# A four-layer model on eight cores: each layer in one block, bf16 increments in the recurrence, expert work ahead of the heads

## The chip, the cores and the metric

The kernel runs on the 8 NeuronCores of one Trainium2 chip. Each core computes one sequence of the batch, 512 tokens of 128 features, through all four layers; the cores exchange nothing. The metric is the device time in microseconds (us) of the slowest core.

## What is computed

Cut from the reference. Every layer adds (something like attention) x silu(something like a feed-forward net) to x.

```python
x = x + L0_attn(ln(x)) * silu(L0_ffn(ln(x)))      # and likewise layers 1, 2, 3
# L0_attn: a recurrence over the tokens, y fed back into its own inputs
def step(carry, inp):
    state, y_prev = carry
    xBC = silu(xBC_t + y_prev @ W_rxbc.T)
    dtr = silu(dt_t + y_prev @ W_rdt.T)
    dt = softplus(dtr + dt_bias); dA = exp(dt * A)
    state = state * dA + dt * x_h * B
    y = (state * C).sum(-1) + D_param * x_h
    g = y * silu(z_t)
    yn = g * rsqrt(mean(g * g) + EPS) * norm_w
    return ((state, yn), yn @ W_out.T)
# L0_ffn: each token goes to the one of 8 experts with the largest x @ centroids.T (128 -> 512 -> 128)
# L1_attn: one causal head. L1_ffn: three cycles of
tf = coupling_net(out)                            # 128 -> 64 -> 32 -> 1, gelu, gelu, gelu, sigmoid
out = out + (0.1 + adaptive_range * (0.7 * gf + 0.3 * tf - 0.5) * 2.0) * twist(out)
# L2_attn: 16 causal heads of 8 features, a slope times the distance as bias
# L2_ffn: 16 experts of 64 hidden features, the 8 best of each token weighted, one shared expert
y = einsum('neh,ehd->ned', silu(g) * u, w_down)
routed = einsum('ned,ne->nd', y, combine)
# L3_attn: 16 heads, a learned position bias times a gate of the token, then out_w
# L3_ffn: 128 -> 512, butterfly, gelu, butterfly, 512 -> 128
```

## The kernel before

Everything is held with features in the 128 partitions and the 512 tokens in columns. A *stage* (L24) is a block of instructions on all engines with its own semaphores; it ends with a clearing of the semaphores and a barrier over all engines. What a stage computes can't begin before the stage ahead of it has ended on every engine.

**Layer 0.** The recurrence is solved as a fixed point: a *sweep* computes y of all 512 tokens from the y of the sweep before, in four chunks of 128 tokens. The program runs START_SWEEPS = 3 sweeps on bf16 weights and then SWEEPS = 5 in fp32, the first one from y = 0. In a sweep TensorE multiplies y with w_rdt (L453) and with w_r (L457, 8 products of 128x512, in fp32 each as two passes, recorded apart). From the first comes dt and its logarithmic decay lda (VectorE, L764). GpSimd (L593) and VectorE (L771) each multiply lda into halves of a mask, "lda_upto"; products with it give the decays (L475). Activations (L644), transposes of x (L446), the chunk states, the products inside a chunk, the norm (L674 to L679) and y (VectorE, L847) follow. In the waits of this loop TensorE has *fill*: units of the 8 experts (L398 up, L406 down), spread over the sweeps by the table FILL, by places in a sweep ("after" is behind the norm's product). Which expert a token takes is found in sweep 0. After the last sweep the change of y is reduced to a flag, and if it is above SETTLED = 2^-13 a branch runs more sweeps; here it is not entered.
Behind the last sweep SyncE issues 16 loads of position bias for layer 3 (load_bias, L1796, 448 KB each).

**Layer 1** has a layernorm, a stage for q, k and v, one for the causal head, one for the global net, then a hardware loop of three times one stage for the coupling cycle (L1069 net, L1071 twist, L1080 and L1082 activations, L1088 to L1095 coupling), then a residual stage.

**Layers 2 and 3** share the stages of 16 heads. A split stage projects q and k and cuts each in three bf16 parts that sum to the fp32 value; SyncE sends the six parts to DRAM (L1244). The gate stage computes shares of experts (layer 2) or the bias' gates (layer 3). SyncE then loads, for each of 4 groups of heads, 3 + 3 stacks of 24 rows (L1262), so that one bf16 product over 72 of 96 rows gives fp32 scores. The heads (64 tiles): scores (L1339), bias and maximum on VectorE (L1441), exp on ScalarE (L1389), transposes (L1347), copies (L1322, L1324), product with v (L1357); then sums turned (L1377) and spread (L1380). Layer 2's expert stage follows: for each pair of experts up-projections (L1586, L1589), the shares spread by a product (L1593) and copied (L1615), two multiplications on VectorE, the down product (L1601). Layer 3 has an out projection stage, a stage of 4 up and 4 down products (L1895 on), and both have a residual stage.

## Time and profile before

| | |
|---|---|
| median of 3 runs | 674.78 us (670.37 to 695.28) |
| the profiled execution | 673.01 us |
| its span on the slowest core, core 2 | 671.2 us (cores 655.2 to 671.2) |
| TensorE busy | 508.6 us (76% of the span) |
| VectorE busy | 364.0 us (54%) |
| ScalarE busy | 327.2 us (49%) |
| GpSimd busy | 149.1 us (22%) |
| mean granted TensorE clock, core 2 | 0.815 of full |

The engines run in parallel, so busy times do not add up to the span. A row of the timeline gives start and length in us, the engine, the line of the kernel, and in brackets how long the engine had been idle and what released it; "PEq" is TensorE's own sequencer, "issue" is a wait for nothing that the profile shows. Rows of one line close together are printed as one, with their count (x8). TensorE's clock is given as a share of its full 2.4 GHz; 0.50 is the 1.2 GHz level.

### The profile page before, as it was taken

The page shows a single profiled execution, that of the slowest core. Times are in us where ns is not written, and L with a number is a line of the kernel's source. Part 1 is how long each engine was busy: PE and PEld are TensorE (multiplying, and loading weights), DVE is VectorE, ACT ScalarE, POOL GpSimd, SP SyncE. Part 2 cuts the span into 40 slices and gives each one's busy share as a digit, 9 for nine tenths or more (in the row PEclk, how much of TensorE's full clock was granted, in tenths as well). Part 3 has the DMA queues.
Part 4 walks back from the last instruction along what each step waited for, and adds up shares of the span by engine and source line. Part 5 has one row for each costly group of instructions (what it writes and reads, how often), then busy time and mean ns, then how long its engine had stood idle before and what let it go on. Part 6 is the DMA issues. An engine that isn't in the chain of part 4 may idle for free. (4 is left out here: it accounts for less than half of the span.)

```text
span 671.2 us, 9712 instructions; the slowest of 8 cores (655.2 to 671.2 us)
## 1 busy us (share of the span) xinstructions
PE 508.6 (76%) x3100; PEld 309.6 (46%) x3100; DVE 364.0 (54%) x980; ACT 327.2 (49%) x772; POOL 149.1 (22%) x153
## 2 busy tenths in 40 slices
PE   4945458899999999995156884379979952699965
PEld 3823223346465656562135663246633331377743
DVE  3957767757364747474012334258822334499931
ACT  5836252533333334343125435379942242499954
POOL 0021463110101111101332001062000010699900
PEclk9766759899899999998567555569977966699987
DMA  5810355000000000004920000211000001210000
GB/s 150 221 55 1 127 175 157 0 1 1 0 1 1 1 0 1 0 1 139 248 57 0 0 0 5 69 79 40 3 1 0 0 0 53 76 62 2 2 1 16
DMA packets 13945, 29.33 MB, mean 44 GB/s; under 512 B 4500, under 2 KB 8548, under 8 KB 13380
## 3 DMA queue, kind: packets, MB, share of 16 engines
q1 hardware_dynamic: 13892, 28.68, 14.1%
q8 instruction: 27, 0.44, 0.3%
q14 instruction: 26, 0.21, 0.1%
HBM read 26.74 MB, written 1.93 MB: 43 GB/s over the span
## 5 line engine op out<-in xcount | busy, mean ns | idle before, releaser
L1389 ACT ACTIVATE l_sc<-l_sc,l_nmax 128x512 f32<-128x512 f32 (+3 forms) x128 | 81.0, 636 | 16.4 <-DVE l_nmax L1441 16.0
L1441 DVE CUSTOM_DVE_ANT_0 l_sc<-bank,l_gb 128x512 f32<-128x512 f32 (+3 forms) x128 | 71.6, 584 | 26.8 <-PE bank L1339 25.2
L1347 PE MATMUL bank<-ident,l_sc 128*128 128x128 f32 x416 | 71.3, 286 | 3.8 <-ACT l_sc L1389 2.9
L1414 POOL TENSOR_TENSOR l_gb<-l_position_bias,l_gate 128x512 f32<-128x512 f32 x56 | 58.1, 1061 | 17.3 <-POOLq L43 11.1
L1347 PEld LDWEIGHTS bank<-ident,l_sc 128*128 128x128 f32 x416 | 50.0, 144 | 25.0 <-ACT l_sc L1389 20.6
L1339 PE MATMUL bank<-k_stack,q_stack 96*128 96x512 bf16 (+3 forms) x128 | 45.2, 365 | 4.0 <-DMA k_stack<-l_parts_dram 4.0
L593 POOL TENSOR_TENSOR l_lda_upto<-l_upto,l_lda 128x512 f32<-128x512 f32 x10 | 10.2, 1039 | 143.5 <-DVE l_lda L764 143.5
L1324 DVE COPY l_PT<-bank 128x512 f32<-128x512 f32 (+3 forms) x64 | 37.6, 587 | 3.6 <-PE bank L1347 3.1
L674 ACT ACTIVATE l_t<-l_g 128x512 f32<-128x512 f32 (+1 forms) x16 | 10.1, 630 | 55.5 <-DVE l_g L842 55.5
L457 PE MATMUL bank<-l_Y,l_w_r 128*128 128x512 f32 x80 | 37.0, 617 | 0.0
L1231 POOL MEMSET l_vm<- 128x2048 f32 x2 | 3.6, 1810 | 135.4 <-POOLq L43 135.4
L1322 ACT ACTIVATE l_PT<-bank 128x512 f32<-128x512 f32 (+3 forms) x64 | 32.0, 500 | 0.2 <-PE bank L1347 0.2
L1357 PE MATMUL bank<-l_PT,l_vm 128*32 128x128 f32 x832 | 29.6, 278 | 1.8 <-DVE l_PT L1324 1.8
L398 PE MATMUL bank<-l_xe,l_position_bias 128*128 128x512 f32 x64 | 30.5, 610 | 0.0
L406 PE MATMUL bank<-l_position_bias 128*128 128x512 f32 x64 | 29.2, 599 | 0.0
L66 PE MATMUL bank<-x,ones_mean 128*128 128x128 f32 x24 | 6.2, 439 | 28.8 <-issue 17.7
L644 ACT ACTIVATE l_act<-l_act 128x512 f32<-128x512 f32 (+1 forms) x28 | 17.2, 628 | 16.6 <-DVE l_act L768 16.5
L1389 ACT ACTIVATION_READ_ACCUMULATOR l_sc<-l_sc,l_nmax 128x1 f32 x128 | 24.5, 192 | 0.0
L1357 PEld LDWEIGHTS bank<-l_PT,l_vm 128*32 128x32 f32 x832 | 20.9, 110 | 7.2 <-ACT l_PT L1322 4.4
L658 ACT ACTIVATE l_decay<-bank 128x512 f32<-128x512 f32 x32 | 18.0, 590 | 12.6 <-PE bank L475 12.6
L457 PEld LDWEIGHTS bank<-l_Y,l_w_r 128*128 128x128 f32 x80 | 15.4, 198 | 17.6 <-issue 17.6
L820 DVE TENSOR_TENSOR l_GM<-l_decay,l_Gm 128x512 f32<-128x512 f32 (+1 forms) x32 | 23.3, 729 | 0.0
(379 smaller groups left out, 1092.8 us busy)
## 6 DMA issues: line engine op xcount, KB each, us to landing
l_position_bias<-l_bias_rows_dram SPq DMA_DIRECT2D x16, 448.0 KB, 12.2
l_position_bias<-in_w SPq DMA_DIRECT2D x2, 2048.0 KB
q_stack<-l_parts_dram SPq DMA_DIRECT2D x24, 96.0 KB
k_stack<-l_parts_dram SPq DMA_DIRECT2D x24, 96.0 KB
l_xe<-moe_pick SPq DMA_DIRECT2D x1, 2048.0 KB, 8.9
l_position_bias<-moe_coef SPq DMA_DIRECT2D x1, 2048.0 KB, 9.2
l_parts_dram<-l_parts SPq DMA_DIRECT2D x12, 128.0 KB
w_l_wg<-in_l_wg SPq DMA_DIRECT2D x1, 576.0 KB, 6.0
```

What stands on the lines that cost most here:

```text
L398: pe.matmul(bank[:, :], w["w1"][:, e, f * P:(f + 1) * P], w["xe"][:, e, :], start=(e == 0), stop=False)
L406: last = pe.matmul(ps[UP_BANKS[e % 2]][:, :], w["w2"][:, e, f, :], w["h"][:, f, :], start=(f == 0), stop=(f == FT - 1))
L457: last = pe.matmul(ps[n][:, :], w_r[:, h, p * P:(p + 1) * P], Y[:, h, 0:TOK], start=(h == 0), stop=(h == 1))
L820: dve.tensor_tensor(GM[:, c, :, :], decay[:, c, :, :], Gm[:, c, :][:, None, :].to_broadcast([P, NHM, P]), ALU.mult).then_inc(s["GM_done"], 1)
L1322: engine.activation(dst, src, ACT.Copy).then_inc(s["act_copied"], 1)
L1324: engine.tensor_copy(dst, src).then_inc(s[copier(n) + "_copied"], 1)
L1339: pe.matmul(ps[sc_bank[n % NBUF]][:, 0:width(n)], stacks[0][:, g, c, i * P:(i + 1) * P], stacks[1][:, g, c, 0:width(n)], start=True, stop= ...
L1347: last = pe.transpose(ps[t_bank[n % NTURN]][:, j * P:(j + 1) * P], sc[:, n % RING, j * P:(j + 1) * P], mem["ident"][:, :])
L1357: last = pe.matmul(ps[out_bank][cols, i * P:(i + 1) * P], vm[:, g, j, cols], PT[:, m % 2, c, j, :], start=False, stop=(g == GROUPS - 1 and ...
L1389: act.activation(sc[:, n % RING, 0:k], sc[:, n % RING, 0:k], ACT.Exp, scale=-1.0, bias=nmax[:, n:n + 1], accum_out=rsum[:, i, h:h + 1]).th ...
L1414: pool.tensor_tensor(gb[:, n % NGATE, :], bias(h, i), gate[:, i, h:h + 1].to_broadcast([P, NT]), ALU.mult).then_inc(s["pool_gated"], 1)
L1441: dve.tensor_tensor_reduce(sc[:, n % RING, 0:k], ps[sc_bank[n % NBUF]][:, 0:k], b, 1.0, 3e38, ALU.add, ALU.min, nmax[:, n:n + 1]).then_inc ...
```

## The change

It changes no result beyond rounding, and works at these places:

- Layer 0 runs 2 + 5 sweeps. The products of y with w_r and w_rdt are made in bf16: w_r is kept in up to three bf16 parts, and what is fed back is Yb, the bf16 rounding of the change of y against Y, whose products add onto pin and dt_raw. The half of y that comes first is fed back first. GpSimd adds Yb to Y and makes all of lda_upto. The choice of experts moves to the setup ahead of sweep 0; FILL is spread anew. If the flag says no, three more sweeps run, each with an ending of its own.
- The bias loads move into layer 1's block, four at a time.
- Layer 1 is one block: attention and three unrolled cycles in one order, no loop, no barriers between them; the twist is one product of 512 columns.
- Layer 2 is one block: up-projections, silu and product stand ahead of the heads; shares go through DRAM to all partitions and are multiplied in by GpSimd during the heads; the 9 down products follow the heads. Layer 3 is one block: up, gelu and down ahead of the heads, out projection behind.
- The rows of q and k are ordered by head dimension (by_dim), so that a part goes to DRAM as 128 contiguous rows. The stacks come in 8 DMAs a layer: 3 of q and 1 of k for group 0, the same for groups 1 to 3 together.

```diff
-MORE_SWEEPS = 2
-START_SWEEPS = 3
+MORE_SWEEPS = 3
+W_PARTS = 3
 SETTLED = 2.0 ** -13
...
-            with nc.Fori(0, MORE_SWEEPS - 1):
-                recurrence(nc, mem, [m])
-            recurrence(nc, mem, [m], out)
+            nc.all_engine_barrier()
+            with nc.Fori(0, MORE_SWEEPS):
...
-FILL = {1: dict(cross=2, own=3, tail=3, after=4),
-        2: dict(head=2, cross=3, own=4, tail=3, after=4),
-        3: dict(tail=3, after=5), 4: dict(tail=3, after=5), 5: dict(tail=3, after=5), 6: dict(tail=3, after=5),
-        7: dict(tail=3, after=5)}
+FILL = {0: dict(cross=1, own=4, tail=3, after=4), 1: dict(head=1, cross=2, own=4, tail=3, after=4), 2: dict(head=1, tail=3, after=6),
+        3: dict(tail=3, after=4), 4: dict(head=1, tail=3, after=4), 5: dict(head=1, tail=3, after=4), 6: dict(head=1, tail=3, after=5)}
...
+                def feed_back(h):
+                    if k:
+                        need(pe, "fed_back", k - 1, h + 1)
+                    for n, p in enumerate(PRE):
+                        for part in range(parts):
+                            last = pe.matmul(ps[n][:, :], w_r[:, part, h, p * P:(p + 1) * P], Yb[:, h, 0:TOK],
+                                             start=(h == 0 and part == 0), stop=(h == 1 and part == parts - 1), skip_group_check=True)
+                        if h:
+                            last.then_inc(s["pre_mm"], 1)
+
                 if fed:
+                    feed_back(0)
                     if k:
-                        need(pe, "y_done", k - 1, 2)
+                        need(pe, "fed_back", k - 1, 2)
                     for c in range(CK):
                         for h in range(2):
-                            last = pe.matmul(dt_bank[:, c * NHM:(c + 1) * NHM], Y[:, h, chunk(c)], w_rdt[:, h, :], start=(h == 0), stop=(h == 1))
+                            last = pe.matmul(dt_bank[:, c, 0:parts, :], Yb[:, h, chunk(c)], w_rdt[:, h, 0:parts, :], start=(h == 0), stop=(h == 1))
                     last.then_inc(s["dt_mm"], 1)
-                    for n, p in enumerate(PRE):
-                        for h in range(2):
-                            last = pe.matmul(ps[n][:, :], w_r[:, h, p * P:(p + 1) * P], Y[:, h, 0:TOK], start=(h == 0), stop=(h == 1))
...
-                    dve.tensor_tensor(new, g[:, j, :], rs[:, :], ALU.mult).then_inc(s["y_done"], 1)
+                    if low:
+                        dve.tensor_tensor(m["Yb"][:, j, 1:], g[:, j, :], rs[:, :], ALU.mult).then_inc(s["fed_back"], 1)
+                    else:
+                        dve.tensor_tensor(g[:, j, :], g[:, j, :], rs[:, :], ALU.mult).then_inc(s["y_done"], 1)
+                        need(dve, "y_done", k, j + 1)
+                        need(dve, "y_kept", k, 0)
+                        if k < LAST:
+                            dve.tensor_tensor(m["Yb"][:, j, 1:], g[:, j, :], m["Y"][:, j, :], ALU.subtract).then_inc(s["fed_back"], 1)
...
+    sent = signal[f"q_sent_{part}" if side == Q_SIDE else "k_sent"]
+    sp.dma_start(dram[side, part, :, :, :].rearrange("d h t -> (d h) t"), t["parts"][:, side, part, :]).then_inc(sent, 16)
...
-    sp.wait_ge(signal["sent"], 16 * 2 * PARTS)
-
-    for g in groups:
-        for side in range(2):
-            for i in range(PARTS):
-                row = dram[side, i if side == 0 else 0, g, 0, 0, :]
-                step = 0 if side == 0 else P * NT
-                sp.dma_start(stacks[side][PARTS * HD * i:PARTS * HD * (i + 1), g, :, :].rearrange("r c t -> r (c t)"),
-                             bass.AP(row.tensor, row.offset, [[step, PARTS], [GROUPS * NT, HD], [1, GROUPS * NT]])).then_inc(signal[STACKS_LOADED[g]], 16)
-
...
+def load_queries(sp, dram, stacks, signal, part, groups):
+
+    sp.wait_ge(signal[f"q_sent_{part}"], 16)
+    first = dram[Q_SIDE, part, 0, groups.start * GROUPS, :]
+    n = (groups.stop - groups.start) * GROUPS * NT
+    rows = slice(PARTS * HD * part, PARTS * HD * (part + 1))
+    sp.dma_start(stacks[Q_SIDE][rows, groups, :, :].rearrange("r g c t -> r (g c t)"),
+                 bass.AP(first.tensor, first.offset, [[0, PARTS], [NH * NT, HD], [1, n]])).then_inc(signal["rest_loaded" if groups.start else "first_loaded"], 16)
+
+
+def load_keys(sp, dram, stacks, signal, groups):
+
+    sp.wait_ge(signal["k_sent"], 16 * PARTS)
+    first = dram[K_SIDE, 0, 0, groups.start * GROUPS, :]
+    n = (groups.stop - groups.start) * GROUPS * NT
+    sp.dma_start(stacks[K_SIDE][0:PAIRS * HD, groups, :, :].rearrange("r g c t -> r (g c t)"),
+                 bass.AP(first.tensor, first.offset, [[0, PARTS], [NH * NT, PARTS * HD], [1, n]])).then_inc(signal["rest_loaded" if groups.start else "first_loaded"], 16)
...
+                    r = rows(e)
                     if e < NPAIR:
-                        if e >= 2:
-                            pe.wait_ge(s["c_done"], e - 1)
-                        pe.matmul(ps[4 + e % 2][:, :], sel[:, e, :], cT[:, :], start=True, stop=True).then_inc(s["c_mm"], 1)
-
-                up(0)
-                for e in range(NPAIR + 1):
-                    if e < NPAIR:
-                        up(e + 1)
-                    r = P if e < NPAIR else 64
-                    pe.wait_ge(s["m2"], e + 1)
...
+                turn_sums(pe, s, mem, t)
+                pe.wait_ge(s["sc_done"], N_TILES)
+                for e in range(3):
+                    down(e)
+                spread_sums(pe, s, mem, t, spread)
+                for e in range(3, NPAIR + 1):
...
+                for i in range(FT3):
+                    up(i)
+                pe.wait_ge(s["g1"], 4)
+                for i in range(FT3):
+                    pe.wait_ge(s["gelu_done"], i + 1)
+                    last = pe.matmul(down_bank[:, :], w_down[:, i, :], hid[:, i, :], start=(i == 0), stop=(i == FT3 - 1))
```

Two places in TensorE's order. The first is the joint between two exact sweeps, where y of the one becomes the input of the next. Before ("L406" is fill, "L552" the norm's sum):

```order
L406 MATMUL bank<-l_position_bias 128x512 x3
L552 MATMUL bank<-l_t,ones 128x512 x2
L406 MATMUL bank<-l_position_bias 128x512 x5
L453 MATMUL bank<-l_w_rdt,l_Y 128x4 x8
L457 MATMUL bank<-l_Y,l_w_r 128x512 x8
L464 MATMUL bank<-l_lda,l_after 128x16
L465 MATMUL bank<-l_lda,ones 128x16
L475 MATMUL bank<-l_lda_upto,l_after 128x512 x2
L446 MATMUL bank<-ident,l_act 128x128 x3
```

After ("L502" is fill, "L629" the norm's sum, "L528" the products with w_r, "L539" those with w_rdt):

```order
L502 MATMUL bank<-l_position_bias 128x512 x3
L629 MATMUL bank<-l_t,ones 128x512 x2
L502 MATMUL bank<-l_position_bias 128x512 x4
L528 MATMUL bank<-l_Yb,l_w_r 128x512 x8
L539 MATMUL bank<-l_w_rdt,l_Yb 128x8 x8
L528 MATMUL bank<-l_Yb,l_w_r 128x512 x8
L502 MATMUL bank<-l_position_bias 128x512
L547 MATMUL bank<-l_lda,l_after 128x16
L548 MATMUL bank<-l_lda,ones 128x16
L556 MATMUL bank<-l_lda_upto,l_after 128x512 x2
```

The eight fp32 products have become twice eight bf16 ones, one lot ahead of the small products for dt and one behind, with a unit of fill less ahead of them.

The second place is the end of the heads of layer 2, from the last product with v on, before ("L1377" turns the sums, "L1380" spreads them; the group of three products for a pair and one down product repeats):

```order
L1357 MATMUL bank<-l_PT,l_vm 32x128 x16
L1377 MATMUL bank<-ident,l_rinv 16x128 x4
L1380 MATMUL bank<-l_gb,w_spread 128x512
L27 UNCONDITIONAL_BRANCH
L1580 UNCONDITIONAL_BRANCH
L1586 MATMUL bank<-l_xn,w_l_wg 128x512
L1589 MATMUL bank<-l_xn,w_l_wu 128x512
L1593 MATMUL bank<-l_cT,w_sel_pair 128x512
L1586 MATMUL bank<-l_xn,w_l_wg 128x512
L1589 MATMUL bank<-l_xn,w_l_wu 128x512
L1593 MATMUL bank<-l_cT,w_sel_pair 128x512
L1601 MATMUL bank<-l_us,w_l_wd 128x512
```

and after:

```order
L1381 MATMUL bank<-l_PT,l_vm 32x128 x16
L1404 MATMUL bank<-ident,l_rinv 16x128 x4
L1577 MATMUL bank<-l_us,w_l_wd 128x512 x3
L1410 MATMUL bank<-l_gb,w_spread 128x512
L1577 MATMUL bank<-l_us,w_l_wd 128x512 x6
L27 UNCONDITIONAL_BRANCH
L61 UNCONDITIONAL_BRANCH
L66 MATMUL bank<-x,ones_mean 128x128 x4
```

Up-projections and the products that spread the shares are gone from here (the former stand ahead of the heads), and two jumps with the barriers in front of them too.

A third place is SyncE's queue in layer 3: what is sent and loaded, before the change,

```order
L1244 DMA l_parts_dram<-l_parts 4x32x512 x6
L27 UNCONDITIONAL_BRANCH
L1823 UNCONDITIONAL_BRANCH
L1262 DMA q_stack<-l_parts_dram 24x1x2048 x3
L1262 DMA k_stack<-l_parts_dram 24x1x2048 x3
L27 UNCONDITIONAL_BRANCH
L1327 UNCONDITIONAL_BRANCH
L1262 DMA q_stack<-l_parts_dram 24x1x2048 x3
```

and with it:

```order
L1255 DMA l_parts_dram<-l_parts 128x512 x2
L1283 DMA q_stack<-l_parts_dram 24x1x2048
L1255 DMA l_parts_dram<-l_parts 128x512
L1283 DMA q_stack<-l_parts_dram 24x1x2048
L1255 DMA l_parts_dram<-l_parts 128x512
L1283 DMA q_stack<-l_parts_dram 24x1x2048
L1255 DMA l_parts_dram<-l_parts 128x512 x2
L1292 DMA k_stack<-l_parts_dram 72x1x2048
L1283 DMA q_stack<-l_parts_dram 24x1x6144 x3
L1292 DMA k_stack<-l_parts_dram 72x1x6144
```

The sends have another shape, and the loads of q stand between them. The loads of keys wait for all three parts of k.

## Rows read from the trace of the kernel before

**Rows 1.** Stretches: us, busy us (instructions) by engine, granted clock, DMA share, GB/s.
```profile
core 2: us, PE busy (x) PEld busy (x) DVE busy (x) ACT busy (x) POOL busy (x), PEclk, DMA share, GB/s
...
58.20:141.40 83.20, 59.14 (x296) 28.21 (x296) 58.34 (x125) 38.95 (x73) 29.06 (x23) 0.77 0.29 93
141.40:306.50 165.10, 161.88 (x824) 92.81 (x824) 95.03 (x206) 62.78 (x113) 17.80 (x16) 0.99 0.00 1
...
315.60:341.60 26.00, 3.94 (x16) 3.56 (x16) 2.32 (x8) 3.61 (x12) 5.29 (x3) 0.50 0.95 234
341.60:406.70 65.10, 49.08 (x186) 35.33 (x186) 20.10 (x70) 28.44 (x72) 8.86 (x5) 0.60 0.00 1
406.70:440.80 34.10, 15.14 (x59) 10.45 (x60) 9.87 (x41) 13.43 (x28) 4.71 (x7) 0.55 0.13 46
440.80:494.60 53.80, 48.73 (x554) 31.23 (x550) 41.48 (x161) 46.98 (x162) 14.27 (x15) 0.94 0.08 32
494.60:542.90 48.30, 41.30 (x70) 13.57 (x70) 14.81 (x27) 15.19 (x25) 0.00 (x0) 0.82 0.00 0
542.90:578.50 35.60, 13.69 (x56) 9.55 (x56) 10.12 (x24) 9.24 (x23) 6.84 (x9) 0.60 0.12 42
...
648.00:667.50 19.50, 12.26 (x40) 9.87 (x40) 3.70 (x16) 9.92 (x19) 0.00 (x0) 0.69 0.00 1
```

**Rows 2.** Timeline, VectorE, y of three sweeps: start, us, engine, line.
```profile
113.83 1.29 DVE L847 TENSOR_TENSOR l_start_Y<-l_g,l_rs 128x512 bf16<-128x512 f32 x2 [2.53 <-ACT l_rs L679]
...
141.39 1.29 DVE L847 TENSOR_TENSOR l_Y<-l_g,l_rs 128x512 f32<-128x512 f32 x2 [2.52 <-ACT l_rs L679]
...
306.51 1.29 DVE L847 TENSOR_TENSOR l_g<-l_g,l_rs 128x512 f32<-128x512 f32 x2 [4.08 <-ACT l_rs L679]
```

**Rows 3.** Timeline: product with w_r in a start sweep, then one exact sweep.
```profile
116.27 1.89 PE L457 MATMUL bank<-l_start_Y,l_start_w_r 128*128 128x512 bf16 x8
...
244.76 7.11 PE L457 MATMUL bank<-l_Y,l_w_r 128*128 128x512 f32 x16
...
247.34 0.18 DVE L764 TENSOR_TENSOR l_lda<-l_dt,l_a_neg 128x16 f32<-128x16 f32 x1
...
252.62 1.54 DVE L771 TENSOR_TENSOR l_lda_upto<-l_upto,l_lda 128x512 f32<-128x512 f32 x1
...
256.39 1.04 PE L446 MATMUL bank<-ident,l_act 128*128 128x128 f32 x8
```

**Rows 4.** Page, costliest groups: busy us, mean ns | idle before, releaser.
```profile
L593 POOL TENSOR_TENSOR l_lda_upto<-l_upto,l_lda 128x512 f32<-128x512 f32 x10 | 10.2, 1039 | 143.5 <-DVE l_lda L764 143.5
```

**Rows 5.** Timeline, end of layer 0 to layer 1.
```profile
310.36 9.39 SPq L1796 DMA_DIRECT2D l_position_bias<-l_bias_rows_dram  x16
...
314.40 1.15 ACT L693 ACTIVATE l_Y<-l_g 128x512 f32<-128x512 f32 x2
...
329.51 0.80 PE L66 MATMUL bank<-x,ones_mean 128*128 128x128 f32 x2 [17.73 <-issue]
...
338.30 1.23 PE L69 MATMUL bank<-ln_sq,ones_mean 128*128 128x128 f32 x5 [6.08 <-issue]
```

**Rows 6.** Page, DMA queues: packets, MB, share of 16 engines.
```profile
q8 instruction: 27, 0.44, 0.3%
```

**Rows 7.** Timeline, TensorE, end of layer 2's heads.
```profile
492.01 0.60 PE L1377 MATMUL bank<-ident,l_rinv 128*16 128x128 f32 x4
...
496.91 2.04 PE L1586 MATMUL bank<-l_xn,w_l_wg 128*128 128x512 f32 x2 [2.50 <-PEq L43]
```

**Rows 8.** DMA view, 418 to 428.9 us: packets, MB, share.
```profile
q1 hardware_dynamic: 792, 0.79, 23.0%
```

**Rows 9.** DMA view, span's end: KB, us to landing.
```profile
out_x<-x SPq DMA_DIRECT2D x1, 256.0 KB, 2.0
```

**Rows 10.** DMA view, 430 to 438 us: packets, MB, share.
```profile
q1 hardware_dynamic: 150, 0.55, 18.0%
```

**Rows 11.** Timeline, TensorE, first scores of layer 3.
```profile
578.51 1.89 PE L1339 MATMUL bank<-k_stack,q_stack 96*128 96x512 bf16 x4 [3.99 <-DMA k_stack<-l_parts_dram]
```

1799 lines of the change are left out of this document (957 added, 842 removed).

## The prediction

> **What bounds the kernel now.** I read the table of stretches first [rows 1], since the four layers have different limits and a share over the whole span hides them. Its stretches end where one stage hands over to the next on core 2, the slowest core. Three kinds appear. In the exact sweeps (141.4 to 306.5) TensorE is busy 161.88 of 165.10 us at full clock, but partly with expert work that only fills waits; what sets the pace is the loop from one y to the next, 33.0 us each ((306.51 - 141.39) / 5) [rows 2]. Between layer 0 and layer 1 (315.6 to 341.6) nobody computes: TensorE is busy 3.94 of 26 us while the DMA engines are busy 95%. Layers 1, 2 and 3 are chains of short stages, in which TensorE runs at the low level of its clock (0.55 to 0.60 of full) except in the two stretches of heads (53.8 us, and 69.5 us from 578.5 to 648.0, the gap between two rows). Both head stretches stay as they are: same tiles, same engines. So the change works on the loop, on the hole, and on what stands around the heads.
>
> **Layer 0, sweeps.** One start sweep of two bf16 ones fed by others goes: y at 113.83 and at 141.39, so 27.6 us [rows 2]. In an exact sweep, fp32 products of y with w_r take 7.11 us on TensorE for 8 products, all after the whole y [rows 3]. A bf16 pass over the same 8 products takes 1.89 us [rows 3]: two parts cost 3.8, three 5.7, and half of them run after the first half of y. The last product then ends about 4 us after the end of y instead of 10, near 246 in the sweep whose rows stand here, instead of 251.87. What waits next is lda (247.34, about the same, since its own products move by less than 1 us). From it GpSimd makes all four products of the decays, 4 x 1.04 = 4.2 us [rows 4], against the last one on VectorE ending at 252.62 + 1.54 = 254.2 now [rows 3]; about 2.7 us earlier. The transposes of x, which wait for the activations and for the products behind them, end at 257.4 now and near 252.5 then: 5 us. Against it stand two subtractions more on VectorE (g - Y, 0.65 us each by the half of a 1.29 [rows 2]), 1.3 us, and a little for the sum over parts. Net 3.5 a sweep, x 5 = 17.5; bounds 2 and 4.5, so 10 and 22. The routing that used to run inside sweep 0 moves into the setup ahead of it; I take 3 us later at the start and 4 us back in the two start sweeps (expert fill is in them, and feeding by halves). Together 27.6 + 17.5 + 1 = 46 (36 to 52).
> The share of GpSimd rests on one thing: VectorE's own product took 1.54 us at 252.62, next to a GpSimd addition [rows 3]; the same product on GpSimd has a mean of 1.04 [rows 4]. The Trainium skill (GPSIMD Engine Reference, Specifications) says that GpSimd shares its SBUF interfaces with VectorE and contends with VectorE instructions that have two SBUF inputs; the trace agrees so far as 1.54 is longer than GpSimd's 1.04. By the row the four cost 4.2 us; by the rule up to 1.54 each, 6.2, where VectorE's work lies beside them. In this kernel most of that work reads PSUM, so I keep 4.2.
> The ending gains nothing and loses 2: GpSimd adds Yb to Y for two halves, behind the last copies.
>
> **Between the layers.** From the end of the last copies (314.40 + 1.15) to the first product of layer 1's layernorm are 14 us, with 17.73 us of TensorE put down to "issue", and a second stall of 6.08 us stands inside the layernorm [rows 5]. In that time 16 transfers of 448 KB, issued from 310.36 on, fill the engines. After the change they are issued in layer 1's block, four at a time, and the jump over the additional sweeps meets idle queues. I take 6 off the 14 (a jump to code far away stays) and 4 of the 6: 10 in all, bounds 2 and 18. A block of instructions comes as a packet of 16 KB, 27 of them in 0.3% of 16 engines' span: 0.003 x 16 x 671.2 / 27 = 1.2 us each [rows 6]. The Trainium skill (Runtime: NRT & Kernel Launch, Instruction fetch mechanics) says that a taken branch whose target isn't in the current two-page window forces a DMA fetch of that page first. By that alone the hole would be one such packet and a barrier, 3 us, and the change would give 17 here; the row of 17.73 says that more than one packet is waited for, on busy queues. That is a rival below.
>
> **Layer 1** is 65.1 us from the first projection to x, TensorE busy 49.08 of it at 0.60 of the clock, ScalarE 28.44 [rows 1]. The change unrolls the three cycles, drops the barriers between seven stages, and lays the attention into the waits of the coupling net. TensorE's work stays, so it becomes the bound: 45 of the 49 (the twist in one product of 512 columns) plus 3 for the last coupling, silu and residual: 48. Gain 17. At full clock the chain through ScalarE would bind instead, near 40 (gain 25); if the transfers moved here stall the fetch of unrolled code once more, 55 (gain 10).
>
> **Layer 2.** From x of layer 1 to the first scores are 34.1 us, and after the heads 48.3 us [rows 1]. The second part nearly goes: 18 up-projections move ahead of the heads, 8 spreading products of the shares (and their copies) go altogether, 9 down products stay. The turned sums end at 492.6; TensorE is at full clock there, and now falls to the low one in the pause to 496.91 [rows 7]. At full clock an fp32 product of 128x512 is 0.9 us (7.11 for 8 [rows 3]); at the low one 1.9 (two records 2.04, which overlap the next [rows 7]). So 9 down products and the spread end at 492.6 + 9.3 = 502, silu, multiplication and addition in four chunks 2.5 more: 504.5 against 542.9, 38.4 less. Ahead of the heads TensorE gets 18 products more, behind 5.5 us of projections: 18 x 0.9 = 16 at full clock, 34 at the low one. With the waits for silu between them the heads start 36 to 54 us after x, instead of 34.1; TensorE is busy there almost without a pause, so I lie near the lower end, with 36.5: 2.4 later. The multiplications by the shares go to GpSimd (8, busy 14.27 of 53.8 us now) under the heads. Net 36 (20 to 41).
> The transfers are earlier than that. Six parts go out with 0.79 MB in 10.9 us, at 23% of 16 engines, under 4 engines' worth [rows 8], in the shape 4x32x512; now the shape is 128x512. The store of x, 128x512 of twice the bytes, lands in 2.0 us [rows 9]. So the parts leave as fast as they are cut, by about 424. The first group of loads is the same bytes as before in 4 transfers instead of 6; the loads run at 0.55 MB in 8 us and 18% of the engines, about 70 to 80 GB/s [rows 10], and nothing in their new shape (24 rows out of 3 copies) spreads them wider: 0.58 MB is 7 us, done by 432.
>
> **Layer 3.** First scores wait for k_stack until 578.5, 35.6 us after x [rows 1, 11]. With the parts sent at once the last load of the first group lands near 569, and TensorE is next: 4 up and 4 down products with gelu between, done near 573. Gain 5. The other three groups are now one set of 1.73 MB, 22 us at those 80 GB/s, so until 591; the 16 tiles of group 0 last 69.5 / 4 = 17.4, until 590.5. Loss 2 (0 to 8, the last if parts leave no faster than now). After the heads the 19.5 us [rows 1] shrink to out projection, bias, multiplication and addition in chunks: 3.5. Gain 16. Net 19 (12 to 23).
>
> **Sum.** 46 - 2 + 10 + 17 + 36 + 19 = 126, from the profiled execution's 673.0 (span 671.2 and 1.8 around it): 547.0. The median of the runs shown is 674.8, 1.8 above that execution.
>
> **The rivals.**
> *Not settled* (ends on the other side). The last sweep must change y by at most 2^-13 = 1.22e-4. Working the reference's recurrence on its inputs in NumPy with two bf16 sweeps and five exact ones, I get a last change of 2.6e-5 to 6.5e-5 over the eight cores; with eight sweeps it was at most 1.0e-5. A factor of 1.9 is left. Should one core fail, three more sweeps run, each now with an ending of its own: 3 x (33 + 9 + 1) = 129 (9 from the last y at 306.51 to the copies' end at 315.55, 1 for a barrier), and a fetch of code like the 14 us: 547 + 143 = 690, slower than before. Chance 5%.
> *Layer 1 stalls.* Bias loads beside unrolled code bring back a stall like the 6.08 and the 17.73 is only halved: + 12, so 559. For it: both stalls lay under the same transfers. Against: four at a time leave gaps. 17%.
> *Low clock ahead of layer 2's heads*: the 18 products at 1.9 us, heads 16 us later, 563. For it: 0.55 in that stretch, and TensorE stayed low long after 496.91 though busy. Against: it was busy only 15.14 of 34.1 us there. 15%.
> *Loads bind*: parts leave no faster than now, layer 3 waits at both points, and layer 2 at the second: 556. The store's row speaks against. 8%.
> *Fetch by one packet*, the page's rule as this kernel would show it: the hole closes to 3 us and the stall goes, 8 more: 539. For it: the queues are empty at the jump. 12%.
> *As summed*: 43%, itself within 532 to 560.
>
> The range that leaves out no more than 2 in 10: 528 to 573. All cases but the first are faster by far more than 2%, which is about what a measurement of this kernel can tell from no change; the first lies at +2.3%, so it splits. Faster 95%, same 2%, slower 3%.
>
> **What the new profile would show.** Seven y in layer 0, the last near 260; periods of 28 to 30 us, with GpSimd alone on the decay products. TensorE's "issue" before layer 1 at 10 us or less, no second stall. Layer 1 at 48 us from its first product to x. Nine down products in one row of about 8 us after the heads of layer 2. First scores of layer 2 36 us after x, of layer 3 30 us. Wrong would be: additional sweeps, a TensorE at the low clock through the up-projections, scores of layer 3 that wait for the second set of stacks by more than 4 us, or a layer 1 that waits for instructions.

## The result, and the profile after

The changed kernel takes 566.2 us (median of 4 runs, 565.4 to 567.3), the kernel before in the same comparison 674.8: a ratio of 0.8405, with an interval of 0.8355 to 0.8455. Some executions of all these kernels are slower, because the cores of one die show a lower granted clock; medians, ranges and counts of runs below leave them out. The forecast was 547.0 us (528 to 573): the sum promised 126 us less, and 107 came. The profiled execution took 566.5 us; its slowest core, core 7, has a span of 564.4 (cores 560.2 to 564.4).

The stretches of the kernel after, in the columns of [rows 1]. In order: up to the third y of layer 0 (here already an exact one), up to the last y, the hole from the last update of Y to layer 1, layer 1, up to the first scores of layer 2, its heads, up to x, up to the first scores of layer 3, and (behind its heads) up to the last x.

```profile
core 7: us, PE busy (x) PEld busy (x) DVE busy (x) ACT busy (x) POOL busy (x), PEclk, DMA share, GB/s
59.90:145.70 85.80, 71.38 (x357) 34.77 (x358) 51.51 (x108) 41.92 (x76) 28.24 (x22) 0.88 0.22 66
145.70:265.10 119.40, 113.61 (x639) 62.26 (x638) 77.66 (x171) 48.84 (x91) 31.99 (x30) 1.00 0.00 1
278.20:289.10 10.90, 3.78 (x16) 3.52 (x17) 2.24 (x8) 3.54 (x13) 0.04 (x1) 0.50 0.03 8
289.10:337.20 48.10, 39.24 (x168) 26.43 (x168) 22.73 (x72) 26.08 (x68) 14.01 (x8) 0.75 0.50 153
337.20:369.70 32.50, 28.72 (x94) 15.84 (x94) 16.73 (x50) 18.37 (x37) 10.79 (x13) 0.80 0.15 49
369.70:433.10 63.40, 47.60 (x553) 31.27 (x550) 41.66 (x161) 47.73 (x162) 18.04 (x16) 0.92 0.22 60
433.10:444.90 11.80, 9.17 (x20) 3.19 (x19) 2.75 (x9) 3.25 (x7) 0.00 (x0) 1.00 0.00 0
444.90:477.30 32.40, 20.47 (x73) 12.07 (x73) 10.86 (x26) 14.26 (x28) 6.80 (x9) 0.78 0.15 45
552.90:559.70 6.80, 3.01 (x10) 1.48 (x10) 4.00 (x16) 3.17 (x7) 0.00 (x0) 0.90 0.00 0
```

All but three are shorter than their partners of before. One is the first, 85.8 us against 83.2, where an exact sweep has taken the place of a start sweep. The two that count are the heads. Those of layer 2, with the same tiles and the same TensorE work (47.60 us against 48.73), take 63.4 us from the first scores to the turned sums, where they took 51.8 (440.8 to 492.6). The heads of layer 3 take 75.6 (477.3 to 552.9, the gap between two rows) instead of 66.4 (578.5 to 644.9, the end of the turned sums; the prediction's 69.5 went on to 648.0). In the page's costliest groups the reason stands beside the scores (L1364):

```profile
L1364 PE MATMUL bank<-k_stack,q_stack 96*128 96x512 bf16 (+3 forms) x128 | 44.6, 360 | 21.1 <-DMA k_stack<-l_parts_dram 21.1
L667 POOL TENSOR_TENSOR l_lda_upto<-l_upto,l_lda 128x512 f32<-128x512 f32 x20 | 20.2, 1039 | 117.1 <-DVE l_lda L809 117.1
L66 PE MATMUL bank<-x,ones_mean 128*128 128x128 f32 x24 | 6.2, 439 | 21.0 <-issue 12.3
```

The 21.1 us are three waits. The timeline of TensorE, then the DMA view of 361 to 391 us:

```profile
390.56 0.29 PE L1364 MATMUL bank<-k_stack,q_stack 96*128 96x128 bf16 x1 [11.47 <-DMA k_stack<-l_parts_dram]
...
477.29 1.89 PE L1364 MATMUL bank<-k_stack,q_stack 96*128 96x512 bf16 x4 [2.86 <-DMA k_stack<-l_parts_dram]
...
499.16 0.61 PE L1364 MATMUL bank<-k_stack,q_stack 96*128 96x512 bf16 x1 [6.81 <-DMA k_stack<-l_parts_dram]
```

```profile
DMA packets 291, 2.21 MB, mean 74 GB/s; under 512 B 34, under 2 KB 34, under 8 KB 146
q1 hardware_dynamic: 290, 2.20, 18.6%
```

The last of the second set's four loads ends its issue at 364.1 (363.42 + 0.69, SyncE's timeline, quoted with experiment 2), and the stacks are there at 390.5, 26 us later. The engines carry them at a DMA share of 18.6%, which is three engines' worth of 16 (3/16 = 18.8%). The copies are the outermost dimension of each load, and there are three. The tiles of group 0 cover only 9.4 us, from 369.7 to 379.1.

The 26 us are not all the second set's own: part of the first set is still under way when the second is issued. In layer 3 both landings stand in the timeline, at 477.29 and 499.16, 21.9 us apart. The DMA view of just this stretch holds the 1.73 MB of the second set:

```profile
DMA packets 153, 1.73 MB, mean 79 GB/s; under 512 B 12, under 2 KB 12, under 8 KB 12
q1 hardware_dynamic: 151, 1.71, 18.3%
```

The rest of the timeline, in pieces: y on VectorE (as [rows 2]); the joint of two exact sweeps on TensorE and GpSimd (as [rows 3]); the way out of layer 0 (as [rows 5]); an up-projection ahead of layer 2's heads; the end of these heads (as [rows 7]).

```profile
116.27 1.29 DVE L880 TENSOR_TENSOR l_Yb<-l_g,l_rs 128x512 bf16<-128x512 f32 x2 [2.53 <-ACT l_rs L750]
145.74 0.69 DVE L882 TENSOR_TENSOR l_g<-l_g,l_rs 128x512 f32<-128x512 f32 x1 [4.08 <-ACT l_rs L750]
236.01 0.69 DVE L882 TENSOR_TENSOR l_g<-l_g,l_rs 128x512 f32<-128x512 f32 x1 [4.09 <-ACT l_rs L750]
...
242.59 0.17 DVE L809 TENSOR_TENSOR l_lda<-l_dt,l_a_neg 128x16 f32<-128x16 f32 x1
...
265.07 0.69 DVE L882 TENSOR_TENSOR l_g<-l_g,l_rs 128x512 f32<-128x512 f32 x1 [4.09 <-ACT l_rs L750]
```

```profile
239.79 1.89 PE L528 MATMUL bank<-l_Yb,l_w_r 128*128 128x512 bf16 x8
...
247.12 1.04 PE L521 MATMUL bank<-ident,l_act 128*128 128x128 f32 x8
...
282.92 2.08 PE L66 MATMUL bank<-x,ones_mean 128*128 128x128 f32 x8 [12.34 <-issue]
...
289.10 2.47 PE L1013 MATMUL bank<-l_xn,w_cn_w 128*128 128x128 f32 x8 [2.40 <-PEq L43]
...
351.73 1.02 PE L1569 MATMUL bank<-l_xn,w_l_wu 128*128 128x512 f32 x2
...
432.49 0.61 PE L1404 MATMUL bank<-ident,l_rinv 128*16 128x128 f32 x4
432.93 2.74 PE L1577 MATMUL bank<-l_us,w_l_wd 128*128 128x512 f32 x6
435.60 1.12 PE L1410 MATMUL bank<-l_gb,w_spread 16*128 16x512 f32 x2
436.65 5.61 PE L1577 MATMUL bank<-l_us,w_l_wd 128*128 128x512 f32 x12
```

```profile
242.85 4.03 POOL L667 TENSOR_TENSOR l_lda_upto<-l_upto,l_lda 128x512 f32<-128x512 f32 x4 [20.31 <-DVE l_lda L809]
246.84 2.13 POOL L655 TENSOR_TENSOR l_Y<-l_Y,l_Yb 128x512 f32<-128x512 f32 x2
```

Seven y, the flag holds, the five exact sweeps take 29.5, 32.15, 29.05, 29.07 and 29.06 us from y to y, the transposes of x (L521) end 12.2 us after y (236.01 to 248.16), and the 9 down products (18 records) fit between 432.93 and 442.3 at full clock.

### The profile page after: what moved, and what is told of

It is laid out like the page before. It is cut to its first block and busy times, and to the rows that moved or that the text cites. A ratio compares the mean times of both kernels' runs of the same rounds, so it can differ in the third digit from the quotient of the medians.

```text
span 564.4 us, 8985 instructions; the slowest of 8 cores (560.2 to 564.4 us)
## 1 busy us (share of the span) xinstructions
PE 445.3 (79%) x2946; PEld 268.8 (48%) x2946; DVE 341.3 (60%) x936; ACT 309.2 (55%) x740; POOL 173.1 (31%) x179
## 3 DMA queue, kind: packets, MB, share of 16 engines
q1 hardware_dynamic: 14452, 30.74, 17.9%
## 5 line engine op out<-in xcount | busy, mean ns | idle before, releaser
L1364 PE MATMUL bank<-k_stack,q_stack 96*128 96x512 bf16 (+3 forms) x128 | 44.6, 360 | 21.1 <-DMA k_stack<-l_parts_dram 21.1
L667 POOL TENSOR_TENSOR l_lda_upto<-l_upto,l_lda 128x512 f32<-128x512 f32 x20 | 20.2, 1039 | 117.1 <-DVE l_lda L809 117.1
L494 PE MATMUL bank<-l_xe,l_position_bias 128*128 128x512 f32 x64 | 33.7, 659 | 0.9 <-POOL l_xe L649 0.9
L745 ACT ACTIVATE l_t<-l_g 128x512 f32<-128x512 f32 (+1 forms) x14 | 8.8, 630 | 43.9 <-DVE l_g L875 43.9
L1381 PE MATMUL bank<-l_PT,l_vm 128*32 128x128 f32 x832 | 30.9, 286 | 1.7 <-DVE l_PT L1351 1.7
L502 PE MATMUL bank<-l_position_bias 128*128 128x512 f32 x64 | 29.7, 599 | 0.0
L1364 PEld LDWEIGHTS bank<-k_stack,q_stack 96*128 96x128 bf16 x128 | 12.9, 103 | 29.8 <-DMA k_stack<-l_parts_dram 22.5
L528 PE MATMUL bank<-l_Yb,l_w_r 128*128 128x512 bf16 x104 | 24.4, 379 | 0.0
L66 PE MATMUL bank<-x,ones_mean 128*128 128x128 f32 x24 | 6.2, 439 | 21.0 <-issue 12.3
L556 PE MATMUL bank<-l_lda_upto,l_after 128*128 128x512 f32 x40 | 20.3, 627 | 2.3 <-POOL l_lda_upto L667 2.0
L1442 POOL TENSOR_TENSOR l_gb<-w_rel,w_slope 128x512 f32<-128x512 f32 x16 | 16.1, 1037 | 11.9 <-DVE l_nmax L1485 11.9
```

What stands on the lines that cost most here:

```text
L494: pe.matmul(bank[:, :], w["w1"][:, e, f * P:(f + 1) * P], w["xe"][:, e, :], start=(e == 0), stop=False)
L502: last = pe.matmul(ps[UP_BANKS[e % 2]][:, :], w["w2"][:, e, f, :], w["h"][:, f, :], start=(f == 0), stop=(f == FT - 1))
L528: last = pe.matmul(ps[n][:, :], w_r[:, part, h, p * P:(p + 1) * P], Yb[:, h, 0:TOK], start=(h == 0 and part == 0), stop=(h == 1 and part = ...
L1364: pe.matmul(ps[SCORE_BANKS[n % NBUF]][:, 0:k], stacks[0][:, g, c, i * P:(i + 1) * P], stacks[1][:, g, c, 0:k], start=True, stop=True).then ...
L1381: last = pe.matmul(ps[OUT_BANK][cols, i * P:(i + 1) * P], vm[:, g, j, cols], PT[:, m % 2, c, j, :], start=False, stop=(g == GROUPS - 1 and ...
```

## The experiments

All are the changed kernel with one edit, unless said otherwise. "y to L66" is the time from the last y of layer 0 to the first product of layer 1's layernorm: 17.85 us in the changed kernel (265.07 to 282.92; 16.6 to 17.2 on its seven other cores), 23.0 before (306.51 to 329.51).

### 1. Each group's stacks loaded and waited for by themselves

```diff
-    for part in range(PARTS):
-        load_queries(sp, dram, stacks, signal, part, REST_OF)
-    load_keys(sp, dram, stacks, signal, REST_OF)
+    for g in range(1, GROUPS):
+        one = slice(g, g + 1)
+        for part in range(PARTS):
+            load_queries(sp, dram, stacks, signal, part, one)
+        load_keys(sp, dram, stacks, signal, one)
...
-        if n % 16 == 0 and g < 2:
-            pe.wait_ge(signal["rest_loaded" if g else "first_loaded"], 16 * STACK_LOADS)
+        if n % 16 == 0:
+            pe.wait_ge(signal[f"loaded_{g}"], 16 * STACK_LOADS)
```

> The changed kernel (566.2 us), but the stacks of groups 1, 2 and 3 are loaded group by group (3 loads of q and 1 of k each, 16 loads a layer in place of 8), and the scores of a group wait for their own group alone. Theory A, that the missing 19 us of my forecast are mostly the waits of 11.5 us (layer 2) and 6.8 us (layer 3) for one lump of 1.73 MB: both waits fall below 1 us and the time is 548 us, give or take 2. Rival B, that the loads as a whole are too slow whatever their order (26 us for three groups, one group of heads takes 13 us in layer 2 and 17 in layer 3): group 1's wait goes, but groups 2 and 3 wait instead in layer 2, and the time stays above 556 us.

Measured: 547.3 us (545.9 to 549.3, 4 runs). The loads are as slow as before, but a group's wait ends with its own: TensorE's wait for k_stack falls from 21.1 to 2.2 us, all of it ahead of layer 3's first scores. The heads of layer 2 take 52.8 us (369.43 to 422.19) in place of 63.4, those of layer 3 66.9 (465.76 to 532.63) in place of 75.6. The page of this kernel:

```profile
L1366 PE MATMUL bank<-k_stack,q_stack 96*128 96x512 bf16 (+3 forms) x128 | 44.3, 357 | 2.2 <-DMA k_stack<-l_parts_dram 2.2
```

### 2. Each copy a DMA of its own

```diff
-                 bass.AP(first.tensor, first.offset, [[0, PARTS], [NH * NT, HD], [1, n]])).then_inc(...
+    for copy in range(PARTS):
+        sp.dma_start(stacks[Q_SIDE][rows.start + HD * copy:rows.start + HD * (copy + 1), groups, :, :]...
+                     bass.AP(first.tensor, first.offset, [[NH * NT, HD], [1, n]])).then_inc(...
...
-STACK_LOADS = PARTS + 1
+STACK_LOADS = PARTS * (PARTS + 1)
```

(and the same for k, whose loads now have 24 outermost rows)

> The changed kernel with its two sets of loads, but each copy of a part is a DMA of its own: 8 rows of q or 24 rows of k from as many rows, where it was 24 or 72 rows out of 3 copies (24 loads a layer in place of 8, same bytes). Theory C, that a load is carried by as many engines as divide its outermost size on both sides (3 with the three copies, 8 and 12 here): the 1.73 MB come in 10 us or less in place of 26, the DMA share in that stretch rises from 0.18 to over 0.4, both waits vanish and the time is 547 us, give or take 2; layer 3's first scores come 2 us earlier. Rival D, that the rate of 70 GB/s is set by the rows being read three times or by SyncE's issue (0.7 us a load): rate and waits stay, 566 us or, with 0.7 us x 9 issues more ahead of the last, 570.

Measured: 542.7 us (542.4 to 544.1, 4 runs), 4 below what was expected. Same bytes, same two sets, same wait; only the outermost dimension went from 3 copies to 8 or 24 rows. SyncE's timeline of the loads of layer 2, in the changed kernel and then in this one, where it is followed by the DMA view of 360 to 373 us, TensorE's first product of group 1 in layer 2, and the page's row of the scores:

```profile
361.11 2.26 SPq L1283 DMA_DIRECT2D q_stack<-l_parts_dram  x3
363.42 0.69 SPq L1292 DMA_DIRECT2D k_stack<-l_parts_dram  x1
```

```profile
357.53 4.14 SPq L1284 DMA_DIRECT2D q_stack<-l_parts_dram  x9
361.71 1.35 SPq L1294 DMA_DIRECT2D k_stack<-l_parts_dram  x3
```

```profile
DMA packets 197, 1.21 MB, mean 93 GB/s; under 512 B 92, under 2 KB 92, under 8 KB 100
q1 hardware_dynamic: 196, 1.20, 71.9%
```

```profile
379.40 0.23 PE L1366 MATMUL bank<-k_stack,q_stack 96*128 96x128 bf16 x1 [1.00 <-DMA k_stack<-l_parts_dram]
```

```profile
L1366 PE MATMUL bank<-k_stack,q_stack 96*128 96x512 bf16 (+3 forms) x128 | 43.3, 348 | 1.9 <-DMA k_stack<-l_parts_dram 1.9
```

The share of the engines goes from 18.6% to 71.9%, and the waits from 21.1 to 1.9 us. Three times as many DMAs cost SyncE 1.9 us more of issue (4.14 against 2.26 for the second set of q), which nothing waits for. The Trainium skill (DMA: Bandwidth & Descriptors, Why a DMA increments its semaphore by 16 and not by 1) says that the number of engines is the largest one up to 16 that divides the outermost non-1 size on both sides. Three copies give 3 engines, 8 rows 8, and of 24 rows 12; the 18.6% (3.0 of 16 engines) and the 71.9% (11.5 of 16) agree.

More engines did not bring as much more speed. The rate rose from 74 to 93 GB/s only, and the second set of layer 2 is there 16.3 us after its last issue (363.06 to 379.40) in place of 26.4, not in the 10 us or less that was expected. Four times the share at 1.3 times the rate means that each engine moved its bytes at about a third of its former speed (74 GB/s over 3.0 engines is 25 each, 93 over 11.5 is 8). So the width that binds the narrow loads is shown, and a second limit behind it, near 90 GB/s, whose cause stays open. It is enough here: the heads of layer 2 take 52.1 us (368.09 to 420.18) and those of layer 3 66.9 (462.07 to 528.94), and layer 3's first scores come 28.5 us after the start of its layernorm in place of 30.8.

### 3. The update of Y at the end of the exact sweep

```diff
-                if k and not is_low(k - 1):
-                    for j in range(2):
-                        keep(k - 1, j)
...
+                if k and not is_low(k - 1):
+                    need(pool, "intra_mm", k, 1)
+                    for j in range(2):
+                        keep(k - 1, j)
```

> The changed kernel, but in an exact sweep GpSimd adds the last increment to Y only once the first products inside the chunks are made, in place of right behind the decay products. Theory E, that VectorE's small product dt_end (1.07 us in place of 0.17) is held by GpSimd's addition, since both read SBUF with two inputs, and that this lies on the loop: dt_end falls back to 0.17 us, and the period of an exact sweep falls by 0.9 us for the four sweeps that have such an addition ahead, so 3 to 4 us in all: 562.5. Rival F, that the row is only long on paper or that slack takes it: 566 us.

Measured: 562.3 us (561.8 to 563.3, 4 runs). The second to fifth exact periods are 31.23, 28.20, 28.21 and 28.21 us, 0.85 to 0.92 less each. One small VectorE product, which depends on none of it, accounts for 0.85 of it. Its group in the changed kernel, and in this one:

```profile
L829 DVE TENSOR_TENSOR l_dt_end<-l_dt,l_small 128x16 f32<-128x16 f32 x7 | 5.4, 776 | 1.0 <-ACT l_small L720 1.0
```

```profile
L830 DVE TENSOR_TENSOR l_dt_end<-l_dt,l_small 128x16 f32<-128x16 f32 x7 | 1.9, 278 | 1.0 <-ACT l_small L721 1.0
```

It has 16 columns and two inputs in SBUF. In the changed kernel it starts at 247.93, with the second of GpSimd's two additions (L655, 246.84, 2.13 us for both), and lasts 1.07 us, until that addition ends; out of its way it takes 0.17 to 0.22. The Trainium skill (SBUF — State Buffer, SBUF: two separate sides) says that the port pair of GpSimd and VectorE is an exclusive lock, held for a whole instruction, when VectorE's has two SBUF inputs. The trace agrees: the short one waits out the long one, and a wait of 0.85 us on the loop's chain costs its full length.

### 4. Sends to DRAM in the outer shape 4x32

```diff
-    sp.dma_start(dram[side, part, :, :, :].rearrange("d h t -> (d h) t"), ...
+    sp.dma_start(bass.AP(row.tensor, row.offset, [[P // 4 * NT, 4], [NT, P // 4], [1, NT]]), ...
```

> The changed kernel, but the six parts of a layer are sent to DRAM in the outer shape 4 x 32 x 512 that they had before the change, to the same places. If the shape is what let the parts leave as fast as they are cut (2.2 us to landing in place of 10), the first scores of layer 3 come 4 to 8 us later, those of layer 2 1 to 4 us later (its expert work hides a part), the second sets later by as much, and the time is 574 us (570 to 580). If it is the room in the queue and not the shape, nothing moves: 566 us.

Measured: 566.8 us (2 runs), waits 20.6 us, median landing of a send 2.1 us against 2.2. Nothing moved. But the two outer sizes lie one behind the other in memory, so this is not the shape of the kernel before, whose rows lay apart. Experiment 5 restores those.

### 5. The old order of rows, sends and loads

`by_dim` is the identity again, a part's send has the outer sizes 4 (stride of one row) and 32 (stride of four), and the loads go group by group, with k's copies apart as the kernel before had them.

```diff
+    sp.dma_start(bass.AP(row.tensor, row.offset, [[NT, GROUPS], [GROUPS * NT, GROUPS * HD], [1, NT]]), ...
...
-    return np.arange(P).reshape(GROUPS, GROUPS, HD).transpose(2, 1, 0).reshape(P)
+    return np.arange(P)
```

> The changed kernel with this part of the change alone undone: q and k in their old row order, parts sent 4 x 32 x 512 to rows that lie apart, and 24 loads a layer of 24 rows, group by group, each group waited for by itself (SyncE's waits are those of the changed kernel). Theory A plus the price of slow sends: the waits of 18 us for the second set go, and the parts leave at under 4 engines' worth, landing in about 10 us in place of 2.2, which costs layer 3 about 5 us and layer 2 nothing or little, since its up-projections end last: 553 us, so this part of the change was by itself a loss of 13. If the sends cost nothing (as putting their outer shape back alone did): 548. If the old loads bind the later groups as well: above 560.

Measured: 554.8 us (554.5 to 556.0, 4 runs), with waits of 6.1 us for k_stack, both ahead of a first group. So this part of the change, taken alone, **cost** 11 us (566.2 - 554.8). Beside experiment 1 it splits in two: the new order of rows, with its contiguous sends and a single load of k for each group, gains 7.5 (554.8 - 547.3, 3.9 of it as shorter waits; these three were not taken apart), the one set for three groups loses 19 (566.2 - 547.3).

### 6. The bias loads at the end of layer 0 again

```diff
+                sp.wait_ge(s["weighted"], NE)
+                out["bias_loads"](sp)
...
-BIAS_BATCH = 4
+BIAS_BATCH = 16
```

(and the loads leave layer 1's block)

> The changed kernel, but the 16 bias loads are issued at the end of layer 0, right behind the last weighing of an expert and without pauses, as before the change, and none in layer 1. Theory G, that these transfers held up the instructions at the jump and in the layernorm: from the last y to layer 1's block it is 35 us again in place of 24, and the time is 577 us. Rival H, that the shorter hole comes from the smaller code in the branch or its barrier: 566 us. Rival I, that the loads cost layer 1 something where they are now: the hole costs 11 more, layer 1 falls by 2 or more, 575 or less.

Measured: 579.4 us (578.5 to 580.6, 3 runs). The first products of the layernorm, TensorE's timeline of this kernel:

```profile
296.49 2.07 PE L66 MATMUL bank<-x,ones_mean 128*128 128x128 f32 x8 [24.07 <-issue]
```

y to L66 is 29.6 us (266.90 to 296.49; 25.0 to 31.7 over the eight cores), 11.7 more than without the transfers. The delay comes in one piece: no second stall stands inside the layernorm, as it did in the kernel before.

### 7. The loads in one batch in layer 1's block

```diff
-BIAS_BATCH = 4
+BIAS_BATCH = 16
```

> The changed kernel with the 16 loads of bias rows of layers 2 and 3 issued in one batch in place of four of four. The kernel's text says that long batches hold up the fetch of instructions at the start of the next block. In layer 1's block the engines are already running when they start. **Theory A, transfers starve the fetch whenever they run:** layer 1's block takes more than its 48.1 us, by 3 us or more: 569 or above. **Theory B, only the fetch right behind a branch is at risk:** layer 1's block stays at 48 us, and the time at 566 (565 to 568).

Measured: 565.4 us (2 runs). Layer 1 from L66 to the next L66 takes 53.7 us (283.56 to 337.22; 55.1 on core 7 of the changed kernel and 53.4 to 53.8 on its other cores), and y to L66 is 16.8. The pauses between batches protect nothing here; what counted was to be behind the jump.

### 8. Three start sweeps

```diff
-START_SWEEPS = 2
+START_SWEEPS = 3
```

> The changed kernel with three bf16 start sweeps in place of two (eight sweeps, as before the change; the table of fill is not extended). One more start sweep costs what it cost before the change, 27.6 us, less the fill that a later sweep then no longer holds: 566 + 25 to 28 = 591 to 594. Under 588 would say that my term for the sweep left out was too large, which would be part of why layer 0 gained 41 and not 46.

Measured: 586.9 us (2 runs), below the 591 to 594 that were expected. The third start sweep takes 25.6 us (119.08 to 144.65; 25.4 to 25.6 over the eight cores), 2 less than the 27.6 that was priced. The last y starts at 292.91, 27.8 us later than in the changed kernel's profile, but that profile's core 7 is early: by the medians of the eight cores it is 25.1. The hole behind it is shorter, with no transfer moved:

```profile
305.95 2.08 PE L66 MATMUL bank<-x,ones_mean 128*128 128x128 f32 x8 [7.21 <-issue]
```

y to L66 is 13.0 us instead of 17.85 (12.7 to 13.5 over the eight cores, against 16.6 to 17.85).

### 9. The flag made to fail

```diff
-SETTLED = 2.0 ** -13
+SETTLED = 2.0 ** -16
```

> The changed kernel with the bound for the last sweep's change at 2^-16 (1.5e-5) in place of 2^-13. By my reckoning in NumPy all eight cores change y by 2.6e-5 to 6.5e-5 in the seventh sweep, so all of them enter the branch and run three more sweeps, each with its ending, and are settled by then. My rival's price was 143 us: 709 us. If the branch is not entered, the last change on the chip is below 1.5e-5 and the margin larger than I took: 566 us. If the second branch were entered too, the time would be some 20 ms.

Measured: 674.3 us (1 run). All cores run the three more sweeps; y follow at 308.36, 345.11 and 381.95 behind 266.68, so 41.7 for the first and 36.8 for each other. Here no jump leads past the additional sweeps, and TensorE's wait is put down to the barrier (PEq) and no longer to "issue":

```profile
392.50 2.04 PE L66 MATMUL bank<-x,ones_mean 128*128 128x128 f32 x8 [4.48 <-PEq L43]
```

The packets of the instruction queues inside the hole, by the DMA view, in the changed kernel (270 to 283 us), and in this one (384 to 393):

```profile
q8 instruction: 2, 0.03, 1.3%
q14 instruction: 3, 0.02, 0.9%
```

```profile
q8 instruction: 1, 0.02, 0.7%
q14 instruction: 1, 0.01, 0.3%
```

y to L66 is 10.55 us, 7.3 less. Of these 1.0 lies in the ending itself, whose x is written 7.7 us after y in place of 8.7; the other 6.3 lie between that x and L66.

### 10. and 11. What beats both

First the edits of experiments 2 and 3 together, then with that of experiment 1 as well.

> The two edits that paid, together: each copy of a stack loaded by a DMA of its own, and Y+=Yb of the exact periods left to the end of the period. They touch different places (the blocks of layers 2 and 3; the sweep of layer 0), so **if both theories hold their gains add**: 542.7 of the wide loads alone, less the 3.8 us that the other edit took off 566.2 (4 periods x 0.87 = 3.5), makes 539 us (537 to 541). The exact periods should read 31.2, 28.2, 28.2, 28.2 and the waits for k_stack on TensorE 2 us together. Rival: an earlier end of layer 0 only lengthens the hole ahead of layer 1's block, which has read 12.3, 24.1, 7.2 and 4.5 us in four kernels: then 541 to 545.

> The kernel before this one in the call, with the loads of each group in a tile of their own as well, so that group 0's turned sums wait for group 0's loads alone. What is left to win is the 1.9 us that TensorE waited for k_stack with wide loads (1.00 of it in layer 2). **Theory: the loads are bound by their bytes**, group 0's land first and the wait goes: 538 us, which is not to be told from 539. **Rival: the issue on SyncE binds** (9 loads of the wide kernel took 4.12 us to issue, 0.46 each; twice as many of them take twice as long): a later group waits in place of the first, and the time is 539 to 542.

Measured: 539.3 us (539.1 to 540.3, 3 runs), a ratio of 0.8036 (0.7992 to 0.8080) to the kernel before; and 538.4 us (537.6 to 539.1, 3 runs), 0.8008 (0.7965 to 0.8052). The gains add. The waits for k_stack are 0.3 and 0.0 us, so 48 loads a layer in place of 24 hold up no group. The two are not told apart.

## Why the prediction was right, and where it was wrong

In us of change, by core 2 before and core 7 after, whose spans differ by 106.8:

| step | predicted | measured |
|---|---|---|
| last y of layer 0 | -46 | -41.4 (306.51 to 265.07) |
| ending, hole, stall in the layernorm | +2 -10 | -11.1 (y to layer 1's block, 35.1 to 24.0) |
| layer 1 | -17 | -17.0 (65.1 to 48.1) |
| x to first scores, layer 2 | +2.4 | -1.6 (34.1 to 32.5) |
| **heads of layer 2** | **0** | **+11.5** |
| behind the heads, layer 2 | -38.4 | -38.5 (50.3 to 11.8) |
| x to first scores, layer 3 | -5 | -3.2 (35.6 to 32.4) |
| **heads of layer 3** | **+2** | **+9.2** |
| behind the heads, layer 3 | -16 | -15.8 (22.6 to 6.8) |

The sum was 19.2 us short. **The step that failed** is "The other three groups are now one set of 1.73 MB, 22 us at those 80 GB/s, so until 591; the 16 tiles of group 0 last 69.5 / 4 = 17.4, until 590.5. Loss 2", and that the same sum was never made for layer 2. Its transfer was right: 21.9 us at 79 GB/s from the one landing to the other. Its cover was not. TensorE was to start the heads 4 us after the first set (573 against 569), but it had been ready 2.9 us before and started with the landing; and group 0 lasted 15.1 us (477.29 to 492.35), not 17.4. So 21.9 - 15.1 = 6.8 us of wait, above the 4 that the prediction itself had named as a sign of being wrong. In layer 2 the forecast's own terms would have given no wait: the set at 25.3 + 22 = 47 us after x, group 0 done at 36.5 + 53.8 / 4 = 50. Measured from x (337.2), the set came at 53.4, the heads started at 32.5 instead of 36.5, and group 0 lasted 9.4 us instead of 13.5: three terms of 4 to 6 us each, and a wait of 11.5. A cover has to be measured where it is used: TensorE comes to the next group's scores before a quarter of the heads is over. Together the two terms miss 18.7 of the 19.2 us. That the other terms add up so well is luck: they are off by up to 4.6 us each, in both directions. Experiments 1 and 2, two unlike edits with the same waits as target, take them from 21.1 us to 2.2 and 1.9, bring both stretches of heads back to within 1 us of before (51.8 and 66.4), and give 547.3 and 542.7.

The rival "loads bind" had the right waits at the right three points, with the wrong reason. Parts leave faster than before: the median send lands in 2.2 us (3.7 in layer 2, where the first loads of q run between them). The loads themselves bind, on the three engines that their shape gives them; the prediction had read that nothing spreads them wider, and took it for harmless.

**The sweeps**: -41.4, 5 short. The start sweep that was left out had taken 27.6 in the kernel before; put back into the changed kernel it costs 25.6 (experiment 8). An exact sweep of the last three gains 3.9 (33.0 to 29.1), but the second takes 32.15. It differs from those behind it in two ways, which were not taken apart: six units of fill stand ahead of it, behind the norm of the sweep before, and its products use three parts of w_r where the later ones use two. And the second y comes 2.4 us later (2.6 to 5.1 when each core is compared with itself) instead of 1 earlier. The working held in its parts: lda 6.6 us after y, four GpSimd products in 4.03 us at 1039 ns (predicted 4.2), transposes of x 4.8 us earlier in the sweep. The contention that the prediction weighed for them never reached them; it sat one instruction further, at VectorE's L829, and cost 0.9 us in each of four sweeps.

**The hole**: -11.1 against -8. "Issue" fell from 17.73 to 12.34 and the stall in the layernorm is gone. Experiment 6 shows that the transfers lengthen the hole by as much as had gone (11.7 us), though it does not bring back the stall inside the layernorm. The rival *fetch by one packet* (3 us) fell: 12.34 us on idle queues. The prediction drew it from the Trainium skill (Runtime: NRT & Kernel Launch, Instruction fetch mechanics), by which a taken branch out of the window forces the fetch of the target page; the trace agrees that something is fetched, but it is five packets and a hole of 12.34 us, so the price of one was too low.

**Layer 1**: 48.1, as forecast, but not for the reason given. TensorE was to be the bound with 45 us at the low clock; it is busy 39.24 of 48.10 at 0.75. The number was hit by two errors of the working that cancel: less TensorE time, and 9 us of waits beside it.

**Layer 2 ahead of the heads**: the rival of the low clock fell. The up-projections run as 1.02 us for two records (L1569 above), the full clock; the stretch reads 0.80.

**Behind the heads** both terms are right to 0.2 us: so many products at a duration read at the right clock. These two terms and layer 1's, 71 us of the 107, were undone in no experiment; they rest on the stretches alone.

**The flag** held, as worked out. Had it failed, the time would have been 674, no change, not 690: three sweeps cost 115.3 us (381.95 - 266.68), less 7.3 of the hole, which is then shorter.

Not explained: why y to L66 is 12.7 to 13.5 us with a third start sweep and 16.3 to 17.9 in the kernels with two. The number of instruction packets does not tell them apart: in the same hole of the changed kernel it is four on core 0, with 16.8 us, and five on core 1, with 17.1, and four with a third start sweep. Where blocks of code begin relative to the jump was not tried. Nor is it known what limits the wide loads at 93 GB/s.

## What to carry to other kernels

When transfers are joined, add up when the whole set lands, and set that against the work that covers it in every place that uses it, with that work's own start and length after the change; here one wait in place of three ate 19 us of a forecast gain of 126, though the rate was foreseen. A stride-0 dimension of copies as the outermost one makes a load narrow: a DMA for each copy costs 0.46 us of issue and took the load from 3.0 to 11.5 engines' worth. The share is not the rate, which rose from 74 to 93 GB/s: read both. An update that is needed only much later should not lie beside the small VectorE instructions of the chain that sets the pace.

## What was not expected of the hardware

- A send of 4x32 rows that lie one behind the other lands as fast as one of 128 rows (2.1 against 2.2 us); with strides that lie apart ([rows 8]) the sends ran at 23.0% of 16 engines, under 4 engines' worth.
- One GpSimd addition of 1.07 us (half of the 2.13 for two) held up a VectorE product of 16 columns from 0.22 to 1.07 us.
- Four times the DMA share (71.9% against 18.6%) brought 1.3 times the rate (93 GB/s against 74). What limits the wide loads no run shows.
- The way past the additional sweeps is paid even with idle queues. y to L66 is 10.5 us when they are run, 17.85 when they are jumped over, and 29.6 when they are jumped over under the transfers. No experiment moved the jump alone.
